# Gated cross-attention with a sparse feed-forward: mask flags added last in the up-projection, the first tile's flags turned in two parts

**Trace summary.** The page is one execution under the profiler, slowest core; times in us unless marked ns, Lnnn a source line. Parts: engine busy times, 40 slices in busy tenths (PEclk is TensorE's granted clock), DMA queues, the critical chain, the costliest instruction groups (busy, mean ns, idle before and its releaser), DMA issues. The chain is left out here.

```text
span 562.1 us, 9239 instructions
## 1 busy us (share of the span) xinstructions
PE 479.3 (85%) x3140; PEld 297.1 (53%) x3140; DVE 443.2 (79%) x674; ACT 321.4 (57%) x568; POOL 170.8 (30%) x165
## 2 busy tenths in 40 slices
PE   0212346479999999999999999999999999999997
PEld 0101123236754676467646755686458645854863
DVE  2989978997998888897899788978997978744211
ACT  3557167867767676667666757566757665620110
POOL 4012027563734323432343233222433331220000
PEclk9755565759999999999999999999999999999999
DMA  7899987975958874968585748584949384921000
GB/s 243 208 196 234 263 216 143 230 146 136 183 124 160 155 126 111 187 133 148 104 177 129 148 96 157 140 154 109 151 101 192 79 139 104 160 58 43 20 1 37
DMA packets 220095, 79.27 MB, mean 141 GB/s; under 512 B 205584, under 2 KB 206224, under 8 KB 220048
## 3 DMA queue, kind: packets, MB, share of 16 engines
q1 hardware_dynamic: 220048, 78.68, 66.4%
HBM read 25.10 MB, written 4.26 MB: 52 GB/s over the span
## 5 line engine op out<-in xcount | busy, mean ns | idle before, releaser
L1071 PE MATMUL psF<-x,w1s 128*128 128x256 f16 x448 | 122.4, 273 | 0.0
L1073 PE MATMUL psF<-x,w1s 128*128 128x256 f16 x448 | 122.1, 273 | 0.0
L1072 PE MATMUL psF<-x,w1s 128*128 128x256 f16 x448 | 122.1, 273 | 0.0
L658 ACT ACTIVATE pe<-ring,nmax 128x512 f32<-128x512 f32 x128 | 86.2, 680 | 16.7 <-DVE nmax L824 16.4
L1087 PE MATMUL psF<-w2h,hh 128*128 128x512 f16 x224 | 85.4, 381 | 0.1
L1088 PE MATMUL psF<-w2h,hl 128*128 128x512 f16 x224 | 84.9, 379 | 0.0
L1089 PE MATMUL psF<-w2l,hh 128*128 128x512 f16 x224 | 84.9, 379 | 0.0
L834 DVE SCALAR_TENSOR_TENSOR ph<-pe,ph 128x1024 f16<-128x1024 f32 x64 | 83.9, 1312 | 0.7 <-ACT ph L669 0.6
L824 DVE TENSOR_REDUCE nmax<-ring 128x2 f32<-128x1024 f32 x64 | 77.9, 1217 | 4.7 <-PE ring L1001 4.6
L1001 PE MATMUL ring<-ks,qs 128*128 128x512 f32 x128 | 50.7, 485 | 28.4 <-ACT pe L658 11.4
L705 ACT ACTIVATE hh<-psF 128x512 f16<-128x512 f32 x56 | 33.3, 594 | 64.7 <-PE psF L1073 64.1
(11 more groups left out here) (113 smaller groups left out, 843.8 us busy)
## 6 DMA issues: line engine op xcount, KB each, us to landing
stage<-in_w SPq DMA_DIRECT2D x42, 256.0 KB, 3.6
ct<-in_ctx SPq DMA_DIRECT2D x16, 256.0 KB, 3.4
xt<-in_x SPq DMA_DIRECT2D x16, 256.0 KB, 3.4
rows<-spare SPq DMA_DIRECT2D x32, 128.0 KB, 3.1
out<-res SPq DMA_DIRECT2D x16, 256.0 KB, 2.9
pt<-ph SPq DMA_TRANSPOSE x128, 3.3
hl<-in_c SPq DMA_DIRECT2D x1, 896.0 KB, 4.9
hh<-in_c SPq DMA_DIRECT2D x1, 256.0 KB, 6.1
```

Of the source, the lines that this page charges most:

```text
L658: act(pe[:, n % ESLOTS, k, :], bank(7 * p + 3 + i)[:, k, :], ACT.Exp, bias=nmax[:, n % 4, k:k + 1], accum_out=ssum[:, p % 4, col:col + 1]) ...
L1071: mm(o, w1s[:, 0, c, cols], xh, start=False, stop=False)
L1072: mm(o, w1s[:, 1, c, cols], xh, start=False, stop=False)
L1073: last = mm(o, w1s[:, 0, c, cols], xl, start=False, stop=(c == NC - 1))
```

**Starting point.**

| what | before |
|---|---|
| median of three runs | 561.5 us (560.72 to 563.54) |
| profiled execution: its own time, its span | 563.92 us, 562.1 us |
| PE busy (matmul) | 479.3 us, 85% |
| DVE busy | 443.2 us, 79% |
| ACT busy | 321.4 us, 57% |
| POOL busy | 170.8 us, 30% |
| flags' matmuls of the up-projection (L1068) | 112, median 273 ns |

**Task.**

```python
# x, ctx: (32, 64, 512); one attention per batch entry, channels 64, positions 512
Q = layernorm(x)
q, k, v = Wq Q + bq, Wk ctx + bk, Wv ctx + bv          # 32, 32 and 64 channels
attention = softmax(q^T k)                              # 512 x 512 per entry
x = x + tanh(g_xattn) * (gamma * v attention^T + ctx)
f = layernorm(x)                                        # 2,048 rows of 512
inter = f @ c1_w.T @ c2_w.T                             # rank 16, then 1,792
idx = argmax of each block of 32 of inter               # 56 winners per row
h = relu(w1[idx] . f)
x = x + tanh(g_ffn) * sum over winners of h * w2t[idx]
```

**Patch.** The flags' matmuls leave `up` and become a step of their own, `choose`, which closes the sums of both groups of a bank; the first w1 matmul of the bank now has the start flag. `up` waits for the transposed rows only, `choose` for the turned flags. For the first tile the flags of each pair are turned in two parts: groups 0 to 3 after two of the four chunks, groups 4 to 6 after all. Relu is released by `choose`. All tables of beats are replaced by new ones, so the order of steps changes on all engines.

```diff
+EARLY = 4
...
-            def turn_mask(p):
+            def turn_mask(p, h=None):
                 t, j = divmod(p, TP)
-                eng.wait_ge(s_eq, MC * (p + 1))
+                v0, v1 = (0, NV) if h is None else ((0, EARLY), (EARLY, NV))[h]
+                eng.wait_ge(s_eq, MC * p + EARLY // 2 if h == 0 else MC * (p + 1))
                 wait(eng, s_hps, NV * (t - 1))
-                turn(eqt[:, t % 2, :, j * P:(j + 1) * P, :].rearrange("p v k s -> p v (k s)").bitcast(BF16),
-                     eq[:, p % 2, :].bitcast(BF16)).then_inc(s_eqt[t % 2][j], 16)
+                turn(eqt[:, t % 2, v0:v1, j * P:(j + 1) * P, :].rearrange("p v k s -> p v (k s)").bitcast(BF16),
+                     eq[:, p % 2, 2 * P * v0:2 * P * v1].bitcast(BF16)).then_inc(s_eqf[j] if h == 0 else s_eqt[t % 2][j], 16)
...
                 if part == 0:
                     if u == 0:
                         for j in range(TP):
-                            eng.wait_ge(s_eqt[t % 2][j], 16 * (t // 2 + 1))
                             eng.wait_ge(s_x2[t % 2][j], 16 * (t // 2 + 1))
...
                     if k == 0:
                         bank_free(eng, 9 * t + v)
-                    mm(o, tieb[:, :], eqt[:, t % 2, v, :, k], start=True, stop=False)
                 for c in range(part * NC // 2, (part + 1) * NC // 2):
                     xh, xl = x2[:, t % 2, c, :], x2[:, t % 2, NC + c, :]
-                    mm(o, w1s[:, 0, c, cols], xh, start=False, stop=False)
+                    mm(o, w1s[:, 0, c, cols], xh, start=(c == 0 and k == 0), stop=False)
                     mm(o, w1s[:, 1, c, cols], xh, start=False, stop=False)
-                    last = mm(o, w1s[:, 0, c, cols], xl, start=False, stop=(c == NC - 1))
-                if part == 1 and k == 1:
-                    last.then_inc(s_hps, 1)
+                    mm(o, w1s[:, 0, c, cols], xl, start=False, stop=False)
+
+            def choose(t, v):
+                for j in range(TP):
+                    if t == 0 and v == 0:
+                        eng.wait_ge(s_eqf[j], 16)
+                    elif v == (EARLY if t == 0 else 0):
+                        eng.wait_ge(s_eqt[t % 2][j], 16 * (t // 2 + 1))
+                for k in range(2):
+                    last = mm(up_bank(t, v)[:, k * TOK:(k + 1) * TOK], tieb[:, :], eqt[:, t % 2, v, :, k], start=False, stop=(k == 1))
+                last.then_inc(s_hps, 1)
...
-PAIR_AT = [16.76, 65.4, 110.02, 142.13, 173.13, 204.91, 236.27, 267.77, 299.16, 330.5, 361.44, 392.83, 423.97,
-        455.35, 487.26, 516.67]
...
+PAIR_AT = [15.82, 69.7, 119.5, 153.44, 188.28, 221.74, 256.7, 290.82, 324.81, 359.2, 393.4, 427.4, 461.15, 495.96,
+        530.21, 560.66]
...
-TILE_AT = [151.61, 216.57, 280.26, 343.03, 404.32, 467.89, 529.73, 798.18]
...
+TILE_AT = [156.91, 230.02, 300.01, 367.67, 436.28, 505.75, 574.43, 1455.01]
```

More of the change, by code:

```diff
@@ L41 @@
 TSLOTS = 3
+EARLY = 4
 RES = 6
[L45 to L114, removed]
-             (34.85, "res_stats"), (35.67, "res_sum"), (43.71, "res_power"), (46.58, "y_high"), (46.89, "y"),
-             (47.98, "y_low"), (49.74, "turn_x2"), (50, "rank"), (52.62, "rank_high"), (52.67, "rank_low"),
-             (52.84, "mask", 0), (53.31, "pick", 0), (54.63, "mask", 1), (57.79, "pick", 1), (58.52, "mask", 2),
-             (59.45, "pick", 2), (62.34, "mask", 3), (68.06, "pick", 3), (71.48, "turn_mask")]
@@ L120 @@
-PAIR_TABLES = [PAIR_FIRST] + [PAIR_SECOND] + [PAIR_ITEMS] * 13 + [PAIR_LAST]
-PAIR_AT = [16.76, 65.4, 110.02, 142.13, 173.13, 204.91, 236.27, 267.77, 299.16, 330.5, 361.44, 392.83, 423.97,
-        455.35, 487.26, 516.67]
-TILE_FIRST = [(-7.36, "up", 0, 0), (-5.66, "up", 0, 1), (-5.04, "up", 1, 0), (-1.37, "up", 1, 1),
[7 rows of a table removed]
-              (20.16, "h_low", 5), (21.82, "down", 0, 0), (21.98, "down", 0, 1), (22.28, "up", 12, 1),
-              (23.41, "up", 13, 0), (26.16, "up", 13, 1), (26.97, "down", 0, 2), (28.66, "down", 0, 3),
-              (28.71, "relu", 6), (32.01, "down", 0, 4), (33.67, "down", 0, 5), (34.68, "down", 0, 6),
-              (35.09, "down", 0, 7), (35.28, "down", 0, 8), (36.04, "down", 0, 9), (36.16, "down", 0, 10),
-              (36.4, "down", 0, 11), (37.26, "h_low", 6), (39.03, "down", 0, 12), (39.49, "down", 0, 13),
-              (41.2, "down", 1, 0), (41.82, "down", 1, 1), (42.68, "down", 1, 2), (42.7, "store", 0),
-              (44.15, "down", 1, 3), (44.53, "down", 1, 4), (48.6, "down", 1, 5), (48.99, "down", 1, 6),
-              (49.31, "down", 1, 7), (56.46, "down", 1, 8), (56.51, "send", 0), (58.68, "down", 1, 9),
-              (59.92, "down", 1, 10), (60.67, "down", 1, 11), (62.11, "down", 1, 12), (62.46, "down", 1, 13),
-              (64.26, "store", 1), (103.54, "send", 1)]
@@ L144 @@
-TILE_ITEMS = [(-0.8, "up", 0, 0), (-0.29, "up", 0, 1), (0.43, "up", 1, 0), (2.02, "up", 1, 1), (2.43, "up", 2, 0),
[8 rows of a table removed]
-              (27.69, "relu", 6), (28.15, "down", 0, 0), (29.02, "down", 0, 1), (31.33, "down", 0, 2),
-              (32.03, "down", 0, 3), (32.29, "down", 0, 4), (33.25, "down", 0, 5), (33.41, "down", 0, 6),
-              (33.81, "down", 0, 7), (35.14, "down", 0, 8), (36.15, "h_low", 6), (36.84, "down", 0, 9),
-              (37.03, "down", 0, 10), (37.22, "down", 0, 11), (40.52, "down", 0, 12), (40.72, "down", 0, 13),
-              (40.92, "down", 1, 0), (41.72, "store", 0), (42.23, "down", 1, 1), (42.54, "down", 1, 2),
-              (44.93, "down", 1, 3), (45.95, "down", 1, 4), (46.2, "down", 1, 5), (48.3, "down", 1, 6),
-              (51.81, "send", 0), (53.85, "down", 1, 7), (53.89, "down", 1, 8), (53.97, "down", 1, 9),
-              (54.2, "down", 1, 10), (54.69, "down", 1, 11), (55.87, "down", 1, 12), (56.23, "down", 1, 13),
-              (61.41, "store", 1), (77.08, "send", 1)]
@@ L163 @@
-TILE_LAST = [(-78.2, "up", 0, 0), (-74.92, "up", 0, 1), (-57.17, "up", 1, 0), (-51.02, "up", 1, 1),
[9 rows of a table removed]
-             (278.56, "down", 0, 0), (289.51, "relu", 6), (290.96, "down", 0, 1), (292.96, "down", 0, 2),
-             (304.18, "down", 0, 3), (307.77, "down", 0, 4), (321.9, "down", 0, 5), (333.5, "down", 0, 6),
-             (337.65, "h_low", 6), (338.31, "down", 0, 7), (341.3, "down", 0, 8), (361.58, "down", 0, 9),
-             (365.84, "down", 0, 10), (367.16, "down", 0, 11), (390.58, "down", 0, 12), (393.8, "down", 0, 13),
-             (405.31, "down", 1, 0), (415.82, "down", 1, 1), (426.35, "down", 1, 2), (428.3, "down", 1, 3),
-             (431.31, "down", 1, 4), (431.66, "store", 0), (468.88, "send", 0), (474.6, "down", 1, 5),
-             (478.73, "down", 1, 6), (500.65, "down", 1, 7), (509.52, "down", 1, 8), (518.02, "down", 1, 9),
-             (521.02, "down", 1, 10), (534.25, "down", 1, 11), (542.43, "down", 1, 12), (550.19, "down", 1, 13),
-             (585.08, "store", 1), (588.31, "send", 1)]
@@ L183 @@
-TILE_TABLES = [TILE_FIRST] + [TILE_ITEMS] * 6 + [TILE_LAST]
-TILE_AT = [151.61, 216.57, 280.26, 343.03, 404.32, 467.89, 529.73, 798.18]
-WEIGHT_ITEMS = [(-101.41, "w1_scale", 0), (-67.48, "more_casts"), (-64.7, "w1_high", 0), (-63.68, "w1_high", 1),
[14 rows of a table removed]
-                (55.11, "w1_high", 13), (56.81, "load_weights", 17), (57.77, "load_weights", 18),
[3 rows of a table removed]
-                (70.49, "w2_max", 6), (70.62, "load_weights", 23), (70.76, "load_weights", 24),
-                (71.64, "load_weights", 25), (71.67, "load_weights", 26), (71.77, "w2_max", 8),
-                (71.95, "load_weights", 27), (75.05, "w2_max", 10), (75.25, "w2_max", 12), (75.27, "w2_largest"),
-                (75.6, "load_weights", 28), (77.34, "load_weights", 29), (78.09, "load_weights", 30),
[3 rows of a table removed]
-                (100.54, "w2_high", 4), (102.77, "load_weights", 33), (103.09, "load_weights", 34),
-                (104.21, "w2_low", 3), (106.92, "w2_low", 4), (107.76, "w2_high", 5), (109.21, "load_weights", 35),
-                (110.31, "turn_w1", 12), (113.36, "load_weights", 36), (114.29, "load_weights", 37),
[6 rows of a table removed]
+PAIR_FIRST = [(-339.66, "power"), (-337.13, "xn"), (-334.07, "stats"), (-333.96, "stats_sum"),
+              (-333.73, "ctx_high"), (-331.16, "ctx_low"), (-231.93, "xn_high"), (-148.66, "xn_low"),
+              (-85.06, "proj_q"), (-74.85, "proj_k"), (-71.04, "q_high"), (-56.07, "q_low"), (-56.02, "k_high"),
+              (-51.21, "proj_v"), (-40.21, "v_scale"), (-26.59, "v_high"), (-24.31, "v_low"), (-20.26, "k_low"),
+              (-6.16, "z_ctx"), (-6.11, "energy", 0), (-0.95, "energy_max", 0), (0.91, "energy", 1),
+              (3.93, "energy_exp", 0), (4.18, "energy", 2), (4.25, "p_high", 0), (4.74, "energy_max", 1),
+              (9.6, "turn_v"), (11.53, "energy_exp", 1), (13.46, "load"), (15.95, "p_high", 1),
+              (15.97, "energy", 3), (22.36, "z_add"), (26.25, "turn_high", 0), (28.18, "p_low", 0),
```

(132 more changed lines are left out.)

**Outcome.** The kernel now needs 0.62% more time.

The changed kernel takes 565.06 us (median; 564.86 to 567.15) against 561.5 us before (560.69 to 563.6). The ratio is 1.0062, with a 95% interval of 1.0047 to 1.0078: slower by 0.6%, where 556.5 us was forecast.

A forecast was written before the change was run, and what follows sets the result against it. TensorE was taken to bound the kernel from 130 us almost to the end; about 2.0 us from filled idle time and some 3 us from an earlier full clock, together about 5 us, gave 556.5 us, 548 to 564 in 8 cases of 10.

The forecast's parts named there:

- The first up-projection matmul: First tile: the first bank's 24 matmuls need no flags, so could start before 130.37 us, the second pair's rows being there at 111.78 us.
- the clock to rise earlier: Before 130.4 us: a denser TensorE gets full clock about 6 us before the present rise from 0.60 to 1.00.
- The half turn: First tile, second pair's flags: first half turned some 7 us before the issue at 126.63 us, second chunk picked by 119.84 us.
- The step that failed: Adding the filled idle time and the earlier full clock before 130 us into about 5 us off the kernel's time.
- 2 us of idle time filled: Before 130 us: 4.0 idle microseconds of TensorE filled at half clock remove about 2.0 us of later full-clock work.
- 3 us from the clock: Around 130 us: full clock about 6 us earlier saves some 3 us more.
- the term of about 5 us: Before 130 us: idle time filled (about 2.0 us) and earlier full clock (some 3 us) together.
- The rival: Up to the second pair's rows, VectorE nearly full: new tables bring them 5 us later, about 566 us; chance of slower 0.19.

**Why the prediction was wrong.**

**The main cause.** The change is slower by 3.6 us (565.06 against 561.5 us) because of the new order of the other steps, in the last two tiles above all, not because of where the flags stand. With the old order, by the tables of before, and only the flags moved to the end of each sum the kernel took 562.21 us against 562.06 us before (ratio 0.9995, 0.9973 to 1.0018). With the first bank's 24 matmuls put early as well it took 562.83 against 563.0 us (0.9997, 0.998 to 1.0014). From the first w1 matmul of the seventh tile to the end, the four traces with the new order behind the first tile take 89.0 to 89.4 us and the seven with the old order 86.3 to 86.6 us, whatever order the first tile had; three of the seven have its flags turned in two parts, as the changed kernel has. Of these 2.7 us, 1.6 us are waits of TensorE in the changed kernel, for the turned rows of the last two pairs (1.1 us) and for VectorE's low halves (0.5 us); the kernel before has no wait there. About 0.5 us are two score products (of q and k) that the old order has done by then; the last 0.6 us are not resolved. Up to that matmul no trace shows a loss: the changed kernel is there at 474.2 us, the kernel before at 475.5 us, the kernel with only the flags moved at 474.5 us. So the remaining 0.9 us of the 3.6 are seen in no trace; the median of the kernel before itself lay between 561.5 and 563.0 us from one round of timing to the next.

**What held.** The first up-projection matmul was expected to start soon after the second pair's rows, and the clock to rise earlier. Both came: 114.17 us instead of 130.37 us, and a mean granted clock of 0.90 instead of 0.54 from 112 to 130.4 us. The matmuls of the first bank ran in that stretch, where TensorE had been idle for 4.0 us; but its idle time there did not shrink, it is 5.7 us at the higher clock.

**A smaller miss.** The half turn was taken to leave some 7 us earlier than the whole one, by when the second chunk was picked before. The second pair's left at 123.99 us instead of 126.63 us, 2.6 us earlier: in the new order the second mask product waited 3.1 us for VectorE, which did two other operations ahead of the first pick.

**The step that failed.** The sum took 2 us of idle time filled and 3 us from the clock straight off the end, since TensorE is busy without a gap from 130 us on: it put the waits that an earlier TensorE would meet at nothing. That stretch looked saturated, but it was not yet paced by TensorE. The old order has TensorE and the softmax chain of the fourth pair arriving together: one score product of that pair waits 0.31 us for ScalarE and starts at 138.90 us. With the early bank added, and the flags turned whole, TensorE came there sooner, waited 2.3 us for the flag turn and 1.2 us for ScalarE, and that product started at 138.83 us. With the flags placed behind the second bank, so that this turn was no longer waited for, it waited 2.2 us for VectorE's value halves and 1.4 us for ScalarE, and started at 138.68 us (564.56 against 562.0 us, ratio 1.004, 1.002 to 1.006). With the early bank and whole turns the granted clock was 0.94 from 120 to 130 us, where the kernel before had 0.54, and the time stayed the same. So the lead became waiting within some 10 us, and the term of about 5 us measured as zero within some 1 us in the old order.

In the new order the lead, 30 up-projection matmuls by 130 us where the kernel before had none, was gone by the first matmul of the second tile: 189.06 us, before 189.08 us. From 130.4 to 180 us TensorE's idle time is 3.5 us against 0.9 us, mostly waits for VectorE and GpSimd. Against a late place in the new order the early bank is nevertheless worth 3.7 us or more: with the 24 matmuls put right ahead of their flags the kernel took 571.21 us (ratio 1.0127, 1.0078 to 1.0177). Late, they hold up the products that VectorE is fed by (VectorE is busy for 4.76 of the 10 us from 130 to 140 us instead of 9.54), and the granted clock from 112 to 130.4 us is 0.50 instead of 0.90; which of the two costs the time was not tried.

**The rival.** The slower side was seen as the new tables bringing the second pair's rows 5 us later, at about 566 us. The tables are the cause, but that the time is nearly 566 us is chance: those rows came only 1.1 us later (rank product at 112.91 instead of 111.78 us), and the loss shows in the last two tiles, for which the prediction had no term. A chance of 0.19 was too little for a change that replaces the order of every step on engines of which VectorE is busy for 91 of the 100 us from 20 to 120 us.

**What stays open.** Which entries of the new tables make TensorE wait in the last two tiles, and what the flags turned in two parts cost or bring by themselves in the new order, was not tried. Nor was the early bank in the old order with parts turned where they hold up nothing: the one try put them so that the sync queue waited 5.4 us (569.01 against 562.06 us). Kernels joined from a part of each order don't tell it: they lose where the parts meet, or hold such a badly placed turn. Why the kernel with the first bank's flags behind the second bank took 2.6 us more than before is open too.

**What to carry to other kernels.**

A stretch in which the busiest engine has no gap is not proof that work done earlier shortens the end: look for the first product in it that starts the moment another engine releases it, and ask whether anything moves that release. Where engines walk fixed lists in order, an early step also holds what stands behind it: test an idea with the old order and one step moved before replacing the order, and look at the in-order DMA queue as at an engine. And compare the length of the rest from a common mark to the end over all traces, which separates a loss at the end from a loss at the start even when whole times do not add up; try more than one mark, and count what work lies behind it in each kernel.
